# Early-fusion layer on one core: seven bursts of weighted values a group of heads instead of six

**Profiler page.** How to read it: one execution, slowest core, us unless ns; L and a number is a source line. 1 busy time by engine, 2 the same in 40 slices (tenths; PEclk the granted TensorE clock), 3 DMA queues, 4 the chain that set the end, 5 groups by cost and what they waited for, 6 DMA issues and landing times.

```text
span 3522.7 us, 61583 instructions
## 1 busy us (share of the span) xinstructions
PE 3429.1 (97%) x24340; PEld 2875.5 (82%) x24340; DVE 2802.5 (80%) x6496; ACT 1042.7 (30%) x1622; POOL 539.1 (15%) x795
## 2 busy tenths in 40 slices
PE   7999999999999998999999999999999999999998
PEld 7999845555555554999999999999999999999996
DVE  6787788888888885778878878878878878877876
ACT  4565555556565556210011011011011011011002
POOL 0000023232332333100000000000000000000002
PEclk9999999999999999999999999999999999999999
DMA  6666544444444441300000000000000000000000
GB/s 221 238 233 233 183 120 95 104 99 107 100 104 95 100 97 51 108 1 23 8 16 23 8 16 23 8 23 16 8 23 16 16 16 16 22 10 16 16 1 23
DMA packets 99516, 232.07 MB, mean 66 GB/s; under 512 B 13398, under 2 KB 53974, under 8 KB 99222
## 3 DMA queue, kind: packets, MB, share of 16 engines
q1 hardware_dynamic: 99228, 228.13, 22.1%
HBM read 153.71 MB, written 74.38 MB: 65 GB/s over the span
## 4 chain that ended last, share of the span: by engine, by line
PE 86%; DVE 8%; DMA 3%; issue 2%; ACT 1%; SPq 0%; POOL 0%; POOLq 0%; DVEq 0%
PE ab_ps L1814 13%; PE ab_ps L1816 12%; PE ab_ps L1815 12%; PE ab_ps L1030 7%; PE ab_ps L984 7%; PE ab_ps L1007 5%; PE ab_ps L1874 4%; PE ab_ps L1873 4%; PE ab_ps L1872 4%; DVE b_neg_max L862 3%; PE ab_ps L1849 3%; PE ab_ps L987 2%; PE ab_ps L443 1%; PE ab_ps L444 1%; PE ab_ps L445 1%
## 5 line engine op out<-in xcount | busy, mean ns | idle before, releaser
L1814 PE MATMUL ab_ps<-c_p_hi,c_xt_hi 128*128 128x384 f32 x2560 | 887.8, 347 | 14.5 <-DVE c_qkv_odd L1639 9.4
L1816 PE MATMUL ab_ps<-c_p_hi,c_xt_lo 128*128 128x384 f32 x2560 | 865.8, 338 | 0.0
L1815 PE MATMUL ab_ps<-c_p_lo,c_xt_hi 128*128 128x384 f32 x2560 | 861.7, 337 | 0.0
L862 DVE TENSOR_REDUCE b_neg_max<-ab_ps 128x1 f32<-128x512 f32 (+3 forms) x1536 | 686.1, 483 | 103.7 <-PE ab_ps L987 73.2
L1814 PEld LDWEIGHTS ab_ps<-c_p_hi,c_xt_hi 128*128 128x128 f32 x2560 | 481.7, 188 | 46.4 <-issue 16.6
L1815 PEld LDWEIGHTS ab_ps<-c_p_lo,c_xt_hi 128*128 128x128 f32 x2560 | 482.0, 188 | 26.1
L1816 PEld LDWEIGHTS ab_ps<-c_p_hi,c_xt_lo 128*128 128x128 f32 x2560 | 480.7, 188 | 0.0
L1639 DVE SCALAR_TENSOR_TENSOR c_qkv<-ab_ps,c_w,c_qkv 128x384 f32<-128x384 f32 x600 | 368.7, 616 | 129.1 <-PE ab_ps L1816 124.6
L1639 DVE SCALAR_TENSOR_TENSOR c_qkv_odd<-ab_ps,c_w,c_qkv_odd 128x384 f32<-128x384 f32 x525 | 323.7, 617 | 88.1 <-PE ab_ps L1816 74.2
L1780 DVE SCALAR_TENSOR_TENSOR c_h_res<-ab_ps,c_wn,c_h_res 128x256 f32<-128x256 f32 x630 | 303.6, 482 | 39.6 <-PE ab_ps L1874 7.0
L816 ACT ACTIVATE b_ex_odd<-ab_ps 128x1024 f32<-128x1024 f32 (+1 forms) x256 | 248.2, 971 | 176.4 <-PE ab_ps L1007 169.9
(11 more groups left out here) (203 smaller groups left out, 5898.8 us busy)
## 6 DMA issues: line engine op xcount, KB each, us to landing
a_x_in<-x_t SPq DMA_DIRECT2D x16, 2048.0 KB, 9.5
s_pieces<-a_pieces SPq DMA_DIRECT2D x16, 1920.0 KB, 6.9
s_h<-a_h SPq DMA_DIRECT2D x16, 640.0 KB, 11.4
s_v<-a_v_out SPq DMA_DIRECT2D x16, 640.0 KB, 7.8
b_v_in<-s_v SPq DMA_DIRECT2D x16, 640.0 KB, 12.2
b_h<-s_h SPq DMA_DIRECT2D x16, 640.0 KB, 3.9
s_h<-b_h SPq DMA_DIRECT2D x16, 640.0 KB, 3.1
c_h_ln<-s_h SPq DMA_DIRECT2D x16, 640.0 KB, 3.8
```

The lines of the kernel that those rows point to most:

```text
L862: last = nc.vector.tensor_reduce(neg_max[:, g % 2, j, to:to + 1], mx_bank[:, unit % 2 if b else 0, col:col + k1 - k0], AX.X, ALU.max, nega ...
L1814: nc.tensor.matmul(dst, xt_hi[:, s, c, rows], p_hi[e][:, c], start=(c == 0), stop=False)
L1815: nc.tensor.matmul(dst, xt_hi[:, s, c, rows], p_lo[e][:, c], start=False, stop=False)
L1816: last = nc.tensor.matmul(dst, xt_lo[:, s, c, rows], p_hi[e][:, c], start=False, stop=(c == NC - 1))
```

**Old kernel.**

- time, median of 3 runs: 3523.78 us (3523.46 to 3524.16)
- the profiled execution: time, span: 3524.45 us, 3522.7 us
- TensorE matmul busy, of the span: 97%
- VectorE busy, of the span: 80%
- window 900 to 1000 us (attention): TensorE, VectorE, ScalarE busy: 98.87, 88.67, 59.25 us
- granted TensorE clock, 600 to 1300 us: 1.00

**Task.**

```python
h = jnp.concatenate([tok(x), txt], axis=1)                     # [16, 640, 256]
Q, K, V = (split(Q), split(K), split(V))                       # 16 heads, d_k 16
scores = jnp.einsum('bhqd,bhkd->bhqk', Q, K) / math.sqrt(D_K)
scores = jnp.where(causal, scores, -jnp.inf)
weights = jax.nn.softmax(scores, axis=-1)
attn = jnp.einsum('bhqk,bhkd->bhqd', weights, V)
h = h + (attn.transpose(...).reshape(b, s, 256) @ Wo.T + bo)
h = h + ffn(layernorm(h))
```

**Change tried.** Chunk 1's key tiles 0 and 1 move from the third head's second place to its first. Tile 2 is then alone in the third head's second place, tile 3 alone in the fourth head's first, and tile 4 stays alone in the fourth head's second. Before, tiles 2 and 3 were one burst in the fourth head's first place. No operand, sum or semaphore changes.

```diff
         PV = {(0, 1): (0, (0,)), (1, 0): (0, (1,)), (1, 1): (0, (2, 3)),
-              (2, 1): (1, (0, 1)), (3, 0): (1, (2, 3)), (3, 1): (1, (4,))}
+              (2, 0): (1, (0, 1)), (2, 1): (1, (2,)), (3, 0): (1, (3,)), (3, 1): (1, (4,))}
```

**Outcome.** About level: a run takes 0.17% less time than it did.

The changed kernel takes 3520.55 us (median of 20 runs, 3518.60 to 3522.74) against 3525.84 us before (20 runs, 3523.46 to 3532.78): the ratio of the runs is put at 0.9983, 95% interval 0.9976 to 0.9989, so about 4 to 8 us less. The profiled execution of after took 3522.39 us, its span 3520.7 us.

What follows compares the result with a forecast made beforehand. Attention stage taken as bound by TensorE and VectorE in turn; 14 batches at -0.46 give -6.4 us, seven groups of the first and last batch +1.0, leaving -5.5 us: 3518 us, range 3510 to 3527.

Steps and rivals of the forecast that it cites:

- The 0.46: Forecast gain in us of each of 14 batches with tails: three groups at -0.2 and one at +0.14; together -6.4 us.
- three groups at -0.2: Groups whose third head carries the output projection: early burst fills TensorE's 0.35 us wait, each group 0.2 us shorter.
- the additional burst at 0.14 us: Attention stage: one more burst a group adds 0.14 us of TensorE work, 9 us over 63 groups.
- one (no tail, no wait) at +0.14: A batch's group without output projection in its third head: no wait to fill, so 0.14 us longer.
- The first batch, forecast at +0.14 a group: First and last batch, seven groups together: each 0.14 us longer, +1.0 us in all.
- the 63 of the sum: Number of groups of heads over which 0.14 us more TensorE work each was summed to 9 us.
- the fourth head's shorter first burst: Fourth head: burst 0.21 us shorter, third unit reaches VectorE 0.2 us earlier, where VectorE idled 0.24 us.
- ScalarE's copy of chunk 0, which the early burst must await: Third head's first place: copy ends at 941.95, well before the early burst's new place at about 942.95.
- The way to the other side: After the fourth head VectorE's chain sets the pace; no wait filled, extra bursts cost their fixed part: 3533 us; slower: 0.11.

**Why the time came out as predicted, and which steps did not.**

The main cause: in the attention stage TensorE waited about 0.35 us in the third head of every group of four heads, until VectorE had read the score unit two before it and so given its bank back. The change puts a burst of weighted values (matmuls of the exponentials with the values) into each of the four places for them in the third and fourth heads, and that wait is gone. TensorE's score rows waited 59.3 us for VectorE between 650 and 1250 us before and 44.0 after, and a batch of four groups fell from 60.43 to 59.96 us. With the causal masks cut to one column, which takes away VectorE's long casts, the same change gave the same 0.47 us (60.30 to 59.83). With one burst begun early but six bursts a group as before instead of seven, so that the fourth head's first place stood empty, only 0.07 us were left with cut masks, as the wait moved to that place (0.29 us for VectorE ahead of the fourth head's third unit).

Point by point:

- The forecast of 3518 us (3510 to 3527) stands beside 3520.55. It was a difference of 5.5 us from the base of 3523.78; the medians of 20 runs differ by 5.3. A batch in the middle of the stage was forecast to gain 0.46 us and gained 0.47. From ScalarE's first copy of chunk 0 (the weighted values of the first 512 queries, one copy a group of heads) to the last the profiled executions took 946.88 us before and 942.44 after, 4.4 less; the rest of the 5.3 is less than the spread of the runs, 4 to 9 us.
- The 0.46 is made of two steps which both missed and cancelled, so that its closeness is luck. One was "three groups at -0.2" (the groups whose third head carries the output projection): they gained 0.12. I had priced the additional burst at 0.14 us, by the lengths of two-tile and one-tile bursts in the chain of waits. The burst also delays its own start by 0.08 to 0.09 us (0.14 to 0.15 us from the matmul ahead of it, where such a matmul is otherwise followed within 0.06). That makes about 0.23 a burst, and 0.35 - 0.23 is the 0.12 measured.
- The other was "one (no tail, no wait) at +0.14", the remaining group, without output projection in its third head: it has the wait as well, 0.18 us ahead of the third unit and 0.17 ahead of the fourth, and gained 0.12 like the others. I had looked for one long wait in a row of the chain of waits and passed over two short ones. The first batch, forecast at +0.14 a group, gained as well: from the first copy of chunk 0 to the fifth it took 59.90 us against 60.35. The groups are 64, not the 63 of the sum; at its price that is 0.14 us.
- The sum also counted on the fourth head's shorter first burst bringing its third unit to VectorE 0.2 us earlier. That is worth little: with seven bursts begun early but that burst left at two tiles, a batch took 60.04 us, 0.08 more than with the change; with that burst cut to one tile and nothing begun early, the two groups away from a batch's border took 32.37 us against 32.36.
- That ScalarE's copy of chunk 0, which the early burst must await, ends well before the burst's place holds in the middle of the stage: it ends at 940.12 and the burst starts at 941.21. It does not hold in the last batch, which has no score rows between; there TensorE waits for it:

```profile
1376.73 0.59 ACT L807 COPY b_ot<-ab_ps 128x512 f32<-128x512 f32 x1
...
1377.38 0.38 PEld L1030 LDWEIGHTS ab_ps<-b_ex_odd,b_v_pad_odd 128*32 128x32 f32 x16 [0.33 <-ACT b_ot L807]
```

- The last batch gave back more than the 0.6 us of its four groups: the last four spaces between copies sum to 56.71 us before and 59.30 after, 2.6 us more. This wait and one of 0.45 us like it are a part at most. Half of it lies in the last space, 10.75 us before and 12.06 after. There the early burst stands ahead of the third head's second turned scores, and ScalarE idles 0.74 us before their exponentials, where it had taken two exponentials on end (before, then after):

```profile
1395.83 2.03 ACT L816 ACTIVATE b_ex_odd<-ab_ps 128x1024 f32<-128x1024 f32 x2 [1.14 <-PE ab_ps L1007]
```

```profile
1393.81 0.92 ACT L816 ACTIVATE b_ex_odd<-ab_ps 128x896 f32<-128x896 f32 x1 [0.74 <-PE ab_ps L1007]
```

The last space is 11.64 to 12.13 us long in all five kernels that begin chunk 1 early, and 10.25 to 10.75 in the three that begin it late. The rest was not traced.
- The way to the other side (no wait filled, each burst at its price) did not occur. But two other schedules of these tiles, both with six bursts, one begun early with the fourth head's first place empty and one begun late, were 0.2% slower, for a reason not in the prediction. In the two groups at a batch's border, VectorE's cast of the row maxima's first piece came 0.17 us later against GpSimd's first mask (0.66 us after it instead of 0.49), fell behind the start of the second, and took 0.60 us instead of 0.18. With the masks cut to one column the schedule begun early lost nothing there (27.93 us against 27.94); the one begun late was not run so. The change keeps that cast where it was, ahead of the second mask; that it does is luck of the order, not part of its idea.

**What to carry to other kernels.**

When two engines hand a double buffer back and forth, spread the other work of the one that waits so that each place where it could catch up has some; emptying one place to fill another only moved the wait here. Price an additional burst from the instruction ahead of it to the instruction behind it, as the way in costs too. And look for the wait in every kind of group, as two short ones (0.18 and 0.17 us) weighed as much here as the one that stood out (0.35).

**What the runs showed of the hardware.**

A VectorE cast of 20 columns took 0.18 us when it came before the end of GpSimd's first mask and 0.60 us when it came just after the second had begun; with masks cut to one column it took 0.22. The long one ended about when the mask ended (879.01 us, the mask at 878.95, reckoned at 0.60 us a mask), as if it had stood and not run slower. The Trainium skill, "SBUF — State Buffer", section "Who interferes with whom", says that a cast of VectorE can use a pair of ports shared with GpSimd, and that whoever comes first holds it for the whole instruction while the other fully blocks; the trace agrees, with 0.60 us against 0.18. The consequence was larger than I had thought: with a shift of 0.17 us between the two engines, each of the two groups at a batch's border took 0.2 to 0.4 us longer, more than the 0.12 that the change gains in one.
